# Two decoder layers: stack loads moved apart, and the first layer's query and key weights loaded by column tile

## The diff under test

Two things. In the steps, the key stack of a quad is loaded one step after its query stack rather than right behind it, and the weight pieces of a step are issued ahead of the stack loads. At the start of the first layer, the query and key weights are loaded and split in column tiles (128 columns of all four row blocks) rather than by row blocks of 512 columns; tile 0 of both is issued on ScalarE's queue, the six others on SyncE's behind the input and the rotary tables. TensorE's group n waits for its one tile. (The second layer has its weights already and takes only the first of the two.)

```diff
 # SyncE, start
             if split_x:
                 for k in range(KT):
                     sp.dma_start(xraw[:, k, :], xt_in[0][0][:, k, :]).then_inc(raw_in[k], 16)
-                load_weight(1)
             sp.dma_start(cosr[:, :], cos_in).then_inc(trig_in, 16)
             sp.dma_start(sinr[:, :], sin_in).then_inc(trig_in, 16)
+            if split_x:
+                for c in range(1, KT):
+                    for n in range(2):
+                        sp.dma_start(w_tile(wraw[n], c), w_tile(wts[n], c)).then_inc(tile_in[n][c], 16)
...
 # SyncE, step s
             for s in range(S_END):
+                if piece_of.get(s + 2) is not None:
+                    load_piece(piece_of[s + 2])
                 if s % 4 == 3 and s >= 11 and (s + 5) // 4 < NQUADS:
-                    Q = (s + 5) // 4
-                    load_queries(Q)
-                    if Q % NQ:
-                        load_keys(Q)
+                    load_queries((s + 5) // 4)
+                if s % 4 == 0 and s >= 12 and (s + 4) // 4 < NQUADS and (s + 4) // 4 % NQ:
+                    load_keys((s + 4) // 4)
                 if s % 32 == 29 and (s + 3) // 4 < NQUADS:
                     load_keys((s + 3) // 4)
-                if piece_of.get(s + 2) is not None:
-                    load_piece(piece_of[s + 2])
...
 # ScalarE, start
+            def tile_high(n, c):
+                act.wait_ge(tile_in[n][c], 16)
+                act.activation(w_tile(w_hi[n], c), w_tile(wraw[n], c), ACT.Copy).then_inc(w_hi_done[n], 1)
...
             if split_x:
-                for k in range(KT):
-                    act.dma_start(wraw[0][:, k, :], wts[0][:, k, :]).then_inc(wq_in[k], 16)
+                for n in range(2):
+                    act.dma_start(w_tile(wraw[n], 0), w_tile(wts[n], 0)).then_inc(tile_in[n][0], 16)
                 for k in range(KT):
                     act.wait_ge(raw_in[k], 16)
                     act.activation(x_hi[:, k, :], xraw[:, k, :], ACT.Copy).then_inc(x_hi_done, 1)
-                    weight_hi(0, k)
-                for k in range(KT):
-                    weight_hi(1, k)
+                    if k < 2:
+                        tile_high(k, 0)
+                for c in (1, 2):
+                    tile_high(0, c)
+                    tile_high(1, c)
             for n in range(GROUPS_QK + 1):
                 if n < GROUPS_QK:
                     plane_high(n)
+                if split_x and n < 2:
+                    tile_high(n, 3)
                 if n < 2:
                     plane_middle(n)
...
 # VectorE, start
+            def tile_low(n, c):
+                dve.wait_ge(w_hi_done[n], c + 1)
+                dve.tensor_tensor(w_tile(w_lo[n], c), w_tile(wraw[n], c), w_tile(w_hi[n], c).bitcast(F32),
+                                  ALU.subtract).then_inc(w_done[n], 1)
...
                     dve.tensor_tensor(x_lo[:, k, :], xraw[:, k, :], x_hi[:, k, :].bitcast(F32), ALU.subtract).then_inc(x_split, 1)
-                    weight_lo(0, k)
-                for k in range(KT):
-                    weight_lo(1, k)
+                    if k < 2:
+                        tile_low(k, 0)
+                tile_low(0, 1)
+                tile_low(1, 1)
...
             rope(0)
             rope(1)
+            if split_x:
+                tile_low(0, 2)
+                tile_low(1, 2)
             plane_low(0)
             plane_low(1)
+            if split_x:
+                tile_low(0, 3)
+                tile_low(1, 3)
...
 # TensorE, start
             for n in range(GROUPS_QK):
                 if n >= 4:
                     pe.wait_ge(rope_read, 3 * (n - 4) + 3)
+                if split_x:
+                    pe.wait_ge(w_done[n % 2], n // 2 + 1)
                 for k in range(KT):
                     if split_x and n == 0:
                         pe.wait_ge(x_split, k + 1)
-                    if split_x and n < 2:
-                        pe.wait_ge(w_done[n], k + 1)
                     queries_keys(n, (k,))
```

More of the change, by code:

```diff
@@ L343, in attention_phase @@
         maxt = ps[0][0:3 * QUAD * TT, SC:SC + P]
-        wq_in = [sem(f"wq_in{k}") for k in range(KT)]
+        tile_in = [[sem(f"w{n}_tile_in{c}") for c in range(KT)] for n in "qk"]
         w_in, w_hi_done, w_done = ([sem(f"{name}{n}") for n in "qkvo"] for name in ("w_in_", "w_hi_done_", "w_done_"))
@@ L388, in attention_phase, with w_tile @@
         block = ctx.enter_context(nc.Block())
+        def w_tile(w, c):
+            return w[:, :, c * P:(c + 1) * P]
         Q_RUNS = [(0, 3, 0, True), (3, 2, 1, True), (5, 1, 2, False)]
@@ L745, in _ @@
         def _(act):
+            def tile_high(n, c):
+                act.wait_ge(tile_in[n][c], 16)
+                act.activation(w_tile(w_hi[n], c), w_tile(wraw[n], c), ACT.Copy).then_inc(w_hi_done[n], 1)
             def weight_hi(n, k):
-                act.wait_ge(wq_in[k] if n == 0 else w_in[n], 16)
+                act.wait_ge(w_in[n], 16)
                 act.activation(w_hi[n][:, k, :], wraw[n][:, k, :], ACT.Copy).then_inc(w_hi_done[n], 1)
```

## The computation

```python
def attention(x, wq, wk, wv, wo):               # float32, both layers; the rotary tables differ
    q, k, v = x @ wq.T, x @ wk.T, x @ wv.T      # [4, 512, 512], 32 heads of 16
    q, k = rotary(q), rotary(k)
    scores = einsum('bqhd,bkhd->bhqk', q, k) / 4   # causal
    return (softmax(scores) @ v) @ wo.T

x = layernorm(x + attention(x, L0 weights))
x = layernorm(x + gated_ffn(x))                 # 512 -> 1792 -> 512, weights = mean + coeff * sign(w - mean)
x = layernorm(x + attention(x, L1 weights))
x = layernorm(x + x @ dequantised_nf4.T + bias)
```

## Where the time went without the edit

| | before |
|---|---|
| time, median of 3 | 1673.14 us (1671.21 to 1673.61) |
| profiled execution: its own time | 1681.47 us |
| its span | 1679.7 us |
| PE busy | 1492.1 us (89%) |
| DVE, POOL, ACT busy | 1024.6, 835.7, 727.2 us |
| 0 to 60 us: PE busy, DVE busy, granted clock | 34.29 us, 39.61 us, 0.85 |
| 60 to 500 us: PE busy | 400.6 of 440 us |
| whole span: DMA queue q1, share of 16 engines | 39.5% |

### One profiled run, no edit

One profiled execution on the slowest core, in us unless ns is written; L12 is line 12 of the kernel. 1 busy time (PEld: TensorE's weight loads), 2 busy tenths in 40 slices (PEclk: granted clock), 3 DMA queues, 4 the chain that ended last, 5 costly groups with the idle time before them and its releaser, 6 DMA issues. The chain is left out here.

```text
span 1679.7 us, 25888 instructions
## 1 busy us (share of the span) xinstructions
PE 1492.1 (89%) x8866; PEld 996.7 (59%) x8866; DVE 1024.6 (61%) x2904; ACT 727.2 (43%) x1300; POOL 835.7 (50%) x1070
## 2 busy tenths in 40 slices
PE   6679998998887789999999999767999999988886
PEld 4335554555543578788888888543555555555365
DVE  6577677677667478521411423567767767757647
ACT  3267656656654434211211212225664654653410
POOL 5237547547542668785483681521541631631333
PEclk9699999999998899999999999878999999999898
DMA  6555655765885362330220330436344345357432
GB/s 184 154 137 150 163 147 159 181 173 152 228 230 180 109 230 88 113 88 7 90 81 7 132 113 12 136 113 176 97 106 121 114 126 142 113 168 205 128 126 76
DMA packets 160691, 220.60 MB, mean 131 GB/s; under 512 B 16688, under 2 KB 122672, under 8 KB 156592
## 3 DMA queue, kind: packets, MB, share of 16 engines
q1 hardware_dynamic: 151600, 187.74, 39.5%
q0 software_dynamic: 5120, 29.36, 5.3%
q10 hardware_dynamic: 3840, 1.84, 0.4%
HBM read 152.04 MB, written 66.06 MB: 130 GB/s over the span
## 5 line engine op out<-in xcount | busy, mean ns | idle before, releaser
L943 DVE CUSTOM_DVE_ANT_0 banks<-banks,m_a_later 128x512 f32<-128x512 f32 (+3 forms) x1024 | 479.3, 516 | 204.0 <-PE banks L1208 200.8
L1208 PE MATMUL banks<-m_a_ks,m_a_qs 96*128 96x512 bf16 (+3 forms) x1024 | 231.3, 312 | 44.2 <-DVE m_a_fm L943 31.2
L1246 PE MATMUL banks<-m_a_qs,m_a_ks 99*128 99x512 bf16 (+3 forms) x1024 | 237.7, 309 | 32.7 <-DMA m_a_qs<-m_a_mneg 28.6
L799 ACT ACTIVATE m_a_pt<-banks 128x512 f32<-128x512 f32 x256 | 152.4, 595 | 193.5 <-PE banks L1252 192.3
L1246 PEld LDWEIGHTS banks<-m_a_qs,m_a_ks 99*128 99x128 bf16 x1024 | 91.5, 100 | 201.2 <-issue 106.0
L801 ACT ACTIVATE m_a_pt<-banks 128x768 f32<-128x768 f32 x256 | 207.4, 810 | 6.4 <-PE banks L1252 6.2
L1276 PE MATMUL banks<-m_a_pt,m_a_vaug 128*17 128x512 f32 (+3 forms) x2048 | 180.7, 448 | 5.1 <-ACT m_a_pt L801 3.3
L124 PE MATMUL banks<-m_x_hi,m_part 128*128 128x512 f32 x448 | 176.6, 394 | 7.4 <-DVE m_pl L1684 4.3
L125 PE MATMUL banks<-m_x_lo,m_part 128*128 128x512 f32 x448 | 175.0, 391 | 0.0
L126 PE MATMUL banks<-m_x_hi,m_part 128*128 128x512 f32 x448 | 175.0, 391 | 0.0
L1252 PE MATMUL banks<-m_a_masks,m_a_identb 128*128 128x128 bf16 (+1 forms) x768 | 174.7, 243 | 0.0
(11 more groups left out here) (242 smaller groups left out, 3114.8 us busy)
## 6 DMA issues: line engine op xcount, KB each, us to landing
m_a_qs<-q_planes SPq DMA_DIRECT2D x64, 192.0 KB
m_a_ks<-k_planes SPq DMA_DIRECT2D x64, 192.0 KB
x<-m_y SPq DMA_DIRECT2D x44, 256.0 KB, 2.8
m_a_wpiece<-in_w SPq DMA_DIRECT2D x84, 128.0 KB, 7.2
m_a_meanpiece<-in_mean_w SPq DMA_DIRECT2D x84, 128.0 KB, 7.0
m_raw<-in_w SPq DMA_DIRECT2D x21, 512.0 KB, 7.8
m_raw<-in_mean_w SPq DMA_DIRECT2D x21, 512.0 KB, 7.6
q_planes<-m_pl SPq DMA_DIRECT2D x24, 384.0 KB, 2.5
```

The source lines that it names most:

```text
L799: act.activation(pt[:, G % PTR, 0:T], ps[1][:, 0:T], ACT.Exp, scale=float(D) ** -0.5).then_inc(exp_done, 1)
L943: ins = dve.tensor_tensor_reduce(region, region, later[:, T - c:T], 1.0, LOWEST, ALU.add, ALU.max, fm[:, G // QUAD % 2, G % QUAD, i:i + 1])
L1208: return pe.matmul(ps[0][:, S_AT[i]:S_AT[i] + P * (i + 1)], qs[0:ROWS, q % RING, c0 + i * P:c0 + (i + 1) * P], ks[0:ROWS, q % RING, c0:c0 ...
L1246: return pe.matmul(ps[1][:, ST_AT[j]:ST_AT[j] + T - P * j], ks[0:rows, q % RING, c0 + j * P:c0 + (j + 1) * P], qs[0:rows, q % RING, c0 + P ...
```

## Expected

The start was taken as bound by the load, split, rotary and plane-cut chain, the steps by an almost always busy TensorE. Sum: 1673.1 - 2 (start) - 2 (waits in the steps) = 1669 us, range 1663 to 1675.

## On the chip

Run time stayed within half a per cent, down by 0.35%.

The changed kernel takes 1667.45 us (median of 20 runs, 1663.21 to 1675.17) against 1672.85 us for the kernel before (20 runs, 1667.51 to 1678.87). The ratio is 0.9965, 95% interval 0.9954 to 0.9976 (it is worked out from the runs and is not quite the quotient of the medians): faster by 4.0 to 7.7 us. The medians are 5.4 us apart.

What follows compares the result with a forecast made beforehand.

Steps and rivals of the forecast that it cites:

- What bounds the start: First layer up to 52 us: the chain of loading, splitting, rotary steps and plane cuts bounds it, so earlier matmuls don't count.
- The size of the start's gain: First layer's start: about 2 us sooner at the first row maximum, carried on because everything behind it is in order.
- About 3.2 - 1.3 = 2 us: First rotary step from 18.68 to about 15.5 us, less two subtractions (1.3 us) right ahead of the third.
- Two fit into a gap: VectorE at the start: two of the four tile subtractions put off fit into a gap; the other two take 1.3 us.
- The deferral: VectorE at the start: only four of eight tile subtractions, 0.6 to 0.7 us each, stand ahead of the first rotary step.
- The steps: Spreading stack loads takes 2 us from TensorE's 28.6 us of waits for the small transfer of the maxima.
- The way to the other side: Steps: late keys or a small transfer meeting the displaced burst give 1678 us; slower by over 0.2% had chance 0.12.
- The other form that was named: Steps: the small transfer meets the displaced burst, adding one more wait like the 6.88 us one.

## Afterwards

### Why the forecast time held, and which of its steps did not

The changed kernel took 1667.45 us, against 1669 us forecast and a range of 1663 to 1675 us. That the sum came out near is luck in part: two of its terms were off in opposite ways, the start by 1.9 us too small and the steps by 2 us that did not come.

**What bounds the start: right.** The forecast said that the chain of splits, rotary steps and plane cuts, which ends on VectorE, sets the end of the start, so that only what brings that chain forward counts, and not earlier matmuls. In eight profiles, the kernels before and after among them, the time from the third rotary step to the first row maximum was 22.76 to 22.78 us. Extra matmuls that kept TensorE at the higher pace shortened its key group from 5.0 to 2.9 us and brought the third rotary step only 0.39 us nearer to the first (9.87 us instead of 10.26 us). The chain is not VectorE's alone, though: in between, VectorE stood idle for ScalarE's plane cuts, and those wait for GpSimd's. Before:

```profile
28.33 0.69 DVE L914 TENSOR_TENSOR m_a_pt<-m_a_pt 128x512 bf16<-128x512 f32 x1 [2.06 <-ACT m_a_pt L766]
```

After:

```profile
23.20 0.69 DVE L933 TENSOR_TENSOR m_a_pt<-m_a_pt 128x512 bf16<-128x512 f32 x1 [1.72 <-ACT m_a_pt L775]
```

**The size of the start's gain: too small.** "About 3.2 - 1.3 = 2 us" was forecast; the first row maximum came 3.92 us sooner (51.72 to 47.80 us). The step that failed is the start of the first rotary step, which was at 18.68 us and was put at 15.5 us: it was 13.22 us, since the last input block was there 3.6 us sooner rather than 2.5, and weight tiles landed every 0.9 us behind it. The whole sum, from the traces: 5.46 us (first rotary step from 18.68 to 13.22 us) and 0.39 us for TensorE's pace in the second group, less 1.21 us for two tile subtractions right ahead of the third rotary step, less 0.72 us that is left over: 3.92 us. The 0.72 us is the difference between 11.80 us (first to third rotary step after the change), the 1.21 us, and the 9.87 us (to 0.01 us) seen in four of the five profiles in which no tile subtraction stood between the rotary steps. The fifth is that of the kernel before, with 10.26 us, and one of the four has its unchanged start. So the 0.39 us belong to the profiled execution of the kernel before and not surely to the change. In that stretch one tile subtraction took 1.77 us and another 1.11 us instead of 0.69 us, and GpSimd's sum and plane cut ran 1.75 and 1.44 us instead of 1.29 and 1.17 us. "Two fit into a gap" was therefore not free. That this slowing is the 0.72 us is read from the rows and was not tried by itself.

**The deferral: right in sign.** With all eight tile splits ahead of the first rotary step, the first row maximum stood at 49.39 us; with four deferred, at 47.97 us. Deferring was worth 1.42 us net.

**The steps: the gain did not come.** 2 us were forecast from TensorE's waits for the small transfer of the maxima. With the new step order alone the kernel took 1676.12 us against 1673.30 us (ratio 1.0008, 0.9986 to 1.0029). The step that failed is that loads moved apart would shorten these waits. In the whole change these waits were 27.9 us against 28.6 us, and the longest, at half-megabyte weight parts, was 6.89 us as before (6.88 us). In the first layer up to about 440 us they even grew: 5.9 us with the whole change and 5.7 us with the new step order alone, against 2.4 to 4.2 us in six profiles with the old order, and the stretch took 364.7 and 362.7 us instead of 357.6 to 359.7 us. The order did act elsewhere: GpSimd waited 48.5 us for weight pieces instead of 99.2 us, but 133.6 us instead of 96.1 us for VectorE's reciprocals (`m_a_rec`), so most of that wait only moved. As the forecast said, GpSimd is not the limit, and nothing of it reached the end; SyncE now waits 136.9 us instead of 68.8 us ahead of the same pieces.

**The way to the other side: in part.** Key stacks a step later were to land after their first scores, for 1678 us in all. TensorE's list of waits after the change has one wait for a key stack, 4.1 us at the very first scores, as before (3.7 us) and outside the reordered loads. The other form that was named, a small transfer that meets the displaced loads, is what the longer waits up to 440 us look like: the first of them was 3.3 us instead of 2.4 us. It was far from the 6.9 us feared, and what these loads collide with was not tried by itself.

**The main cause of the measured outcome** is the changed start. With it alone the kernel took 1668.31 us against 1673.30 us, 5.0 us faster (2.0 to 7.9), and with the whole change 5.4 us (4.0 to 7.7). It works through what lands first: the same start with the last two input blocks behind the six later weight tiles put the first row maximum at 52.86 us instead of 47.97 us, later than before the change. The lead grows behind the first row maximum, where it is 3.92 us: when the second small transfer is issued it is 4.7 to 5.3 us, against the three profiles with the old start whose clock did not sink there. In the changed kernel the granted clock stood at 0.50 for the first heads until about 57 us, with the new step order alone until about 62 us. That this is what adds the last 1.5 us was not tried by itself, and both intervals reach down to 4.0 us; single executions of one kernel lie up to 14 us apart.

### What to carry to other kernels

At a cold start, order the loads by what the slowest chain needs first, cut them so that the first link can start, and put off preparatory work on its engine to where that engine waits; but count what such work does to the engine beside it, and what shorter runs cost in rate (here 290 instead of 409 GB/s). A spread of loads that relieved an engine off the path was worth nothing here, however much its waits shrank. And where one execution's clock sags for 7 us, compare traces at a fixed point ahead of it and leave the rest to medians.

### What the runs showed of the hardware that was not expected

- **VectorE and GpSimd slow each other.** In a run with all eight tile subtractions ahead of the rotary steps, GpSimd's sum took 1.29 us. After the change, with a tile subtraction running beside it, the two rows are

```profile
18.59 1.75 POOL L663 TENSOR_TENSOR m_a_pt<-m_a_pt,m_a_work 128x512 f32<-128x512 f32 x1
...
19.11 1.77 DVE L919 TENSOR_TENSOR m_wk_lo<-m_raw_wk,m_wk_hi 128x512 fp32r<-128x512 f32 x1
```

  and the subtraction, 0.69 us when alone, takes 1.77 us; the sum takes 1.75 us. The Trainium skill, page "SBUF — State Buffer", section "Who interferes with whom", says that a VectorE instruction with two SBUF inputs contends with a GpSimd instruction that reads SBUF. The trace agrees: both inputs of the subtraction are in SBUF. The rotary steps, with one input in the PSUM banks, took 0.69 us beside GpSimd.
- **Runs of 512 bytes moved fewer bytes per second than runs of 2 KB.** A 256 KB column tile is read in runs of 512 bytes, where a row block had 2 KB. The queues' share and GB/s are the last two columns, for 13 to 17 us before (mostly the key weight in 2 KB runs) and for 10 to 14 us after (tiles alone):

```profile
13.00:17.00 4.00, 3.24 (x6) 1.67 (x6) 2.43 (x5) 2.59 (x5) 0.00 (x0) 1.00 1.05 409
```

```profile
10.00:14.00 4.00, 4.00 (x13) 3.04 (x12) 2.81 (x6) 2.12 (x4) 0.00 (x0) 1.00 1.20 290
```

  That is 290 against 409 GB/s, with the DMA engines fully busy in both; a tile arrived every 0.90 us. The change won although its tiles moved more slowly, because fewer bytes stood ahead of the first groups. The Trainium skill, page "DMA: Bandwidth & Descriptors", section "Specifications", names 512 bytes as the least transfer for line rate. The trace does not bear that out for these loads: at just 512 bytes they stayed 29% below those with 2 KB.
- **The pace of the first matmuls followed what TensorE had done before.** Before, matmuls of 512 columns started every 0.43 us until 21.4 us, with idle times of 2.36 us and less between the row blocks; with the changed start, whose first groups run without such gaps, they also began at 0.43 us (at 7.65 us) but started every 0.23 us from 12.9 us on. With extra matmuls ahead of the first group and in its gaps, the key group ran at 0.23 us from 16.73 us on. Of the two levels, 1.2 and 2.4 GHz, these are the lower and the higher. The granted clock of the profile reads 1.00 in both stretches of the kernel before (7 to 13 us and 17 to 21.4 us), so at this place the pace of the rows shows the level and that column does not. The Trainium skill, page "TensorE: Matmul & The Clock Gate", section "Wait — 56ns, not 53.3ns?", gives 426.7 and 215.7 ns from start to start for 512 columns at the two levels. The rows have 0.43 us, as it says, and 0.23 us, some 5% more than it says, and the rows decide.
